# Counting a mask as 16-bit pairs read as 32-bit integers, with straight code and new task orders

**Profiler page.** The page is one execution under the profiler, slowest core; times in us unless marked ns, Lnnn a source line. Parts: engine busy times, 40 slices in busy tenths (PEclk is TensorE's granted clock), DMA queues, the critical chain, the costliest instruction groups (busy, mean ns, idle before and its releaser), DMA issues.

```text
span 246.4 us, 9293 instructions
## 1 busy us (share of the span) xinstructions
PE 235.1 (95%) x2823; PEld 189.8 (77%) x2827; DVE 227.5 (92%) x780; ACT 207.2 (84%) x572; POOL 123.3 (50%) x288
## 2 busy tenths in 40 slices
PE   7888999999999999999999999999999999999981
PEld 2545688888888888888878879888888889887770
DVE  4898999999999999999999999999999999978963
ACT  2489978989989988989989899989989899998730
POOL 0235352645555472655654473635555554743644
PEclk9999999999999999999999999999999999999998
DMA  7984000351303112131303113031311010000001
GB/s 214 335 328 132 1 3 3 94 188 45 108 25 109 44 52 96 33 106 43 108 21 98 51 43 106 21 108 47 106 32 39 23 47 3 23 24 4 21 23 48
DMA packets 10550, 18.20 MB, mean 74 GB/s; under 512 B 1296, under 2 KB 7696, under 8 KB 10512
## 3 DMA queue, kind: packets, MB, share of 16 engines
q1 hardware_dynamic: 10512, 17.73, 21.9%
HBM read 15.63 MB, written 2.10 MB: 72 GB/s over the span
## 4 chain that ended last, share of the span: by engine, by line
PE 91%; ACT 4%; issue 2%; DVE 1%; POOL 1%; ACTq 0%; DVEq 0%; POOLq 0%
PE ring L1355 44%; PE bx L1332 6%; PE bx L1285 6%; PE bx L1318 5%; PE bx L1264 4%; PE bx L1321 4%; PE bx L1199 3%; PE bx L1272 3%; PE bx L1216 3%; PE bx L1229 3%; PE ring L1403 3%; PE bx L1297 2%; PE bx L1253 2%; PE bx L1219 1%; ACT x_abs L817 1%
## 5 line engine op out<-in xcount | busy, mean ns | idle before, releaser
L1355 PE MATMUL ring<-hot,vh 128*128 128x128 bf16 (+9 forms) x768 | 115.0, 254 | 0.5
L1355 PE MATMUL ring<-hot,vl 128*128 128x128 bf16 (+9 forms) x768 | 115.4, 251 | 0.0
L1842 DVE SCALAR_TENSOR_TENSOR sums<-ring,sums 128x256 f32<-128x256 f32 (+10 forms) x240 | 98.6, 427 | 5.0 <-PE ring L1355 2.3
L1355 PEld LDWEIGHTS ring<-hot,vh 128*128 128x128 f16 (+1 forms) x768 | 60.8, 103 | 16.2 <-issue 6.6
L1355 PEld LDWEIGHTS ring<-hot,vl 128*128 128x128 f16 (+1 forms) x768 | 61.8, 102 | 3.7
L905 ACT COPY ring<-u_sb 128x192 f32<-128x192 f32 (+8 forms) x160 | 50.7, 366 | 11.6 <-DVE sums L1842 11.6
L663 POOL TENSOR_TENSOR vl<-vf,vh 128x384 f16<-128x384 f32 x32 | 31.1, 972 | 48.1 <-ACT vf L872 32.9
L902 ACT COPY ring<-u_sb 128x512 f32<-128x512 f32 (+1 forms) x80 | 43.9, 569 | 0.6 <-DVE sums L1842 0.5
L717 POOL TENSOR_TENSOR sums<-taken,sums 128x512 f32<-128x512 f32 x16 | 20.7, 1296 | 32.3 <-ACT taken L934 32.3
L823 ACT CAST maskT<-bx 128x512 bf16<-128x512 f32 x32 | 18.7, 596 | 13.6 <-PE bx L1199 13.6
L1817 DVE TENSOR_SCALAR hot<-slotT 128x944 bf16<-128x944 f16 (+6 forms) x112 | 28.4, 281 | 0.0
(11 more groups left out here) (122 smaller groups left out, 471.7 us busy)
## 6 DMA issues: line engine op xcount, KB each, us to landing
adj_sb<-adj SPq DMA_DIRECT2D x16, 512.0 KB, 3.6
x_sb<-x_pairs SPq DMA_DIRECT2D x16, 128.0 KB, 2.1
xT_sb<-xT SPq DMA_DIRECT2D x16, 128.0 KB, 2.1
x_all<-x SPq DMA_DIRECT2D x4, 512.0 KB, 8.2
out<-o_sb SPq DMA_DIRECT2D x16, 128.0 KB, 1.7
wts<-weights SPq DMA_DIRECT2D x1, 417.0 KB, 4.3
cst_general<-general SPq DMA_DIRECT2D x1, 256.0 KB, 5.1
cst_half<-half SPq DMA_DIRECT2D x1, 137.0 KB, 3.4
```

The lines of the kernel that those rows point to most:

```text
L1355: return eng.matmul(to if part == "main" else to[g * HT:g * HT + HT], values, selection, start=False, stop=final, skip_group_check=True)
L1842: eng.scalar_tensor_tensor(out=to, in0=view(pair, part, unit, piece), scalar=0.0, in1=to, op0=ALU.max, op1=ALU.add).then_inc(added[part], 1)
```

**Old kernel.**

| what | value |
|---|---|
| median of 3 | 248.34 us (247.84 to 248.62) |
| profiled execution: time, span | 248.31 us, 246.4 us |
| PE (TensorE) busy | 235.1 us, 95% |
| DVE (VectorE) busy | 227.5 us, 92% |
| ACT (ScalarE) busy | 207.2 us, 84% |
| POOL (GpSimd) busy | 123.3 us, 50% |
| chain that ended last | PE 91%, ACT 4%, issue 2%, DVE 1%, POOL 1% |

**Task.**

```python
mask = (adj > 0.0)                                # 32 x 256 x 256
h  = relu((x @ W1a)[:, :, None, :] + (x[:, :, None, :] - x[:, None, :, :]) @ W1b + b1)
hm = einsum('bjkh,bjk->bjh', h, mask)             # sum over the neighbours of each node
deg = sum(mask, -1)
out = layernorm(x + hm @ W2 + deg[..., None] * b2)
```

**Change tried.**

1. The mask holds 2.0 instead of 1.0 for a neighbour, as a 16-bit float. Its 1024 elements a partition are read as 512 integers of 32 bits, two neighbours in each, and summed in groups of 64. Two small operations then bring the two halves of each sum apart and add them (`pack_counts`, `unpack_counts`). The constant `before` is halved to make up for the 2.0.
2. The test of the six small slots writes them as slot-major, row-minor, so its innermost dimension is six neighbouring elements of the input and of the constant, where it was a repeated element.
3. `ranks` is split into `steps` and `ranks`.
4. `run` is straight code on all engines but PE, which keeps the loop (`run_in_loop`).
5. The order of the calls changes on VectorE, ScalarE, GpSimd and PE. On PE the split of `project` into two or three parts goes, and the gather of the second main unit moves ahead of the next body.

```diff
-            before=earlier + (MARK - OWN) * np.eye(P),
+            before=(earlier + (MARK - OWN) * np.eye(P)) / MASKED,
...
-                eng.tensor_scalar(mask[pair.side][:, :, :], adj_sb[pair.side][:, :, :], 0.0, None,
-                                  ALU.is_gt).then_inc(masked, 1)
+                eng.tensor_scalar(mask[pair.side][:, :, :], adj_sb[pair.side][:, :, :], 0.0, MASKED,
+                                  ALU.is_gt, ALU.mult).then_inc(masked, 1)
 
             def count_masks(pair):
                 eng.wait_ge(masked, pair.n + 1)
...
-                eng.tensor_reduce(counts[pair.side][:, :, :].rearrange("p g c -> p (g c)"),
-                                  mask[pair.side][:, :, :].rearrange("p c (k n) -> p (c k) n", k=NT), AX.X,
-                                  ALU.add).then_inc(counted, 1)
+                eng.tensor_reduce(pair_sums[:, :],
+                                  mask[pair.side][:, :, :].rearrange("p c n -> p (c n)").bitcast(I32)
+                                  .rearrange("p (c n) -> p c n", n=P // 2), AX.X,
+                                  ALU.add).then_inc(summed_pairs, 1)
+
+            def pack_counts(pair):
...
+                eng.tensor_scalar(packed[:, :], pair_sums[:, :], PACKED, None, ALU.mult).then_inc(packed_ready, 1)
+
+            def unpack_counts(pair):
...
+                halves = packed[:, :].bitcast(mybir.dt.uint16).rearrange("p (c two) -> p c two", two=2)
+                eng.tensor_tensor(counts[pair.side][:, :, :].rearrange("p g c -> p (g c)"), halves[:, :, 0],
+                                  halves[:, :, 1], ALU.add).then_inc(counted, 1)
...
                     eng.tensor_tensor(
-                        to.rearrange("p c (r s) -> p c r s", r=n),
-                        slots.unsqueeze(3).broadcast_to([P, TILES * NT, n, number]),
+                        to.rearrange("p c (s r) -> p c s r", r=n),
+                        slots.unsqueeze(2).broadcast_to([P, TILES * NT, number, n]),
...
         def run(eng, body, last=14, first=1):
+
+            for n in range(first, last):
+                body(Pair(0, n), lambda distance: 0 <= n + distance < PAIRS)
+
+        def run_in_loop(eng, body, last=14, first=1):
 
             for n in range(first, 4):
                 body(Pair(0, n), lambda distance: n + distance >= 0)
             with eng.Fori(2, 5) as i:
...
@@ (TensorE's body)
-                if has(-1):
-                    project(old, 2, 5)
-                if has(0):
-                    gather(pair, "main", 1, 0, 1)
-                if has(-1):
-                    project(old, 5, 6)
-                if has(0):
-                    gather(pair, "main", 1, 1, 4)
-                    gather(pair, "main", 2)
+                if has(0):
+                    gather(pair, "main", 2, 0, 3)
                 if has(1):
                     hidden_v(new)
+                if has(0):
+                    gather(pair, "main", 2, 3, 4)
...
                 if has(0):
-                    project(pair, 0, 2)
+                    project(pair)
+                if has(1):
+                    gather(new, "main", 1)
```

More of the change, by code:

```diff
@@ L45 @@
 EPS = 1e-5
+MASKED = 2.0
+PACKED = 2.0 ** -14
 P = 128
@@ L728, in body @@
             def body(pair, has=always):
[L729 to L734, removed]
-                if has(0):
-                    add_taken(pair, 0)
+                older, old, new, second = pair.at(-2), pair.at(-1), pair.at(1), pair.at(2)
                 if has(1):
@@ L739, in body @@
                     low_v(new, 1)
-                if has(0):
-                    residual(pair)
-                if has(1):
-                    degree_bias(new)
+                    residual(new)
+                if has(-2):
+                    scale(older)
                 if has(2):
@@ L746, in body @@
                     corrections(second)
+                if has(-1):
+                    moments(old)
+                    centre(old)
+                if has(1):
+                    add_taken(new, 0)
+                if has(2):
+                    degree_bias(second)
             eng.memset(zeros[:, :], 0.0).then_inc(zeros_set, 1)
@@ L753, in _ @@
             add_weights()
+            low_v(Pair(0, 0), 0)
+            low_v(Pair(0, 0), 1)
+            widen_ident()
+            degrees(Pair(0, 1))
+            corrections(Pair(0, 1))
             degree_bias(Pair(0, 0))
-            low_v(Pair(0, 0), 0)
+            degree_bias(Pair(0, 1))
+            add_taken(Pair(0, 0), 0)
             residual(Pair(0, 0))
             scale_outputs(0)
[L758 to L763, removed]
             low_v(Pair(0, 1), 0)
             low_v(Pair(0, 1), 1)
-            scale_outputs(1)
+            scale_inputs()
             degrees(Pair(0, 2))
             corrections(Pair(0, 2))
-            scale_inputs()
+            residual(Pair(0, 1))
+            scale_outputs(1)
+            add_taken(Pair(0, 1), 0)
+            degree_bias(Pair(0, 2))
             run(eng, body)
-            residual(Pair(0, 14))
-            scale(Pair(0, 11))
+            residual(Pair(0, 15))
             sum_beyond()
-            add_taken(Pair(0, 14), 0)
-            moments(Pair(0, 12))
-            centre(Pair(0, 12))
             low_v(Pair(0, 15), 0)
             low_v(Pair(0, 15), 1)
-            degree_bias(Pair(0, 15))
             add_taken(Pair(0, 15), 0)
+            scale(Pair(0, 12))
             moments(Pair(0, 13))
-            scale(Pair(0, 12))
             centre(Pair(0, 13))
-            residual(Pair(0, 15))
+            scale(Pair(0, 13))
             keep_sum()
-            scale(Pair(0, 13))
             moments(Pair(0, 14))
@@ L915, in seed_joint @@
                     v = u_sb[pair.side][:, :, 0:cap]
-                    last = eng.copy(joint_view(pair, piece),
-                                    v if slots == 1 else v.unsqueeze(3).broadcast_to([P, GROUPS, cap, slots]))
+                    to = joint_view(pair, piece)
+                    last = eng.copy(to if slots == 1 else to.rearrange("p c r s -> p c s r"),
+                                    v if slots == 1 else v.unsqueeze(2).broadcast_to([P, GROUPS, slots, cap]))
                 last.then_inc(seeded["main"], 1)
@@ L961, in body @@
                 elder, older, old, new = pair.at(-3), pair.at(-2), pair.at(-1), pair.at(1)
-                if has(-3):
-                    deviation(elder)
+                if has(0):
+                    copy_slots(pair, 0)
+                if has(-1):
+                    seed(old, "tail", 1)
+                if has(0):
+                    copy_slots(pair, 1)
+                if has(-2):
+                    clamp_small(older)
+                if has(0):
+                    copy_xs(pair)
+                if has(-1):
+                    seed(old, "main", 0)
+                    copy_permT(old)
                 if has(0):
@@ L973, in body @@
                     copy_y(older)
+                if has(-3):
+                    deviation(elder)
                 if has(-1):
@@ L987, in body @@
                     seed(pair, "tail", 0)
-                if has(1):
-                    copy_maskT(new, 0)
                 if has(-1):
@@ L992, in body @@
                 if has(1):
+                    copy_maskT(new, 0)
                     copy_maskT(new, 1)
@@ L1050, in _ @@
             seed_joint(Pair(0, 0))
[L1051 to L1057, removed]
-            run(eng, body, first=2)
-            deviation(Pair(0, 11))
+            run(eng, body, first=2)
+            copy_slots(Pair(0, 14), 0)
+            copy_slots(Pair(0, 14), 1)
+            seed(Pair(0, 13), "tail", 1)
+            clamp_small(Pair(0, 12))
+            copy_xs(Pair(0, 14))
+            seed(Pair(0, 13), "main", 0)
+            copy_permT(Pair(0, 13))
             seed(Pair(0, 13), "main", 1)
             take_out(Pair(0, 13), 0)
+            copy_u_tail(Pair(0, 14))
+            seed(Pair(0, 13), "main", 2)
             copy_u_main(Pair(0, 14))
-            seed(Pair(0, 13), "main", 2)
-            copy_u_tail(Pair(0, 14))
             copy_y(Pair(0, 12))
+            deviation(Pair(0, 11))
             seed(Pair(0, 13), "main", 3)
@@ L1091, in _ @@
             seed(Pair(0, 14), "main", 3)
+            seed(Pair(0, 14), "tail", 2)
+            seed(Pair(0, 14), "main", 4)
+            high_v(Pair(0, 15), 0)
+            high_v(Pair(0, 15), 1)
             full_v(Pair(0, 15), 0)
             full_v(Pair(0, 15), 1)
[L1094 to L1097, removed]
+            deviation(Pair(0, 12))
             seed(Pair(0, 14), "main", 5)
+            seed_joint(Pair(0, 14))
             seed(Pair(0, 15), "tail", 0)
-            seed_joint(Pair(0, 14))
             seed(Pair(0, 15), "tail", 1)
+            clamp_small(Pair(0, 14))
             seed(Pair(0, 15), "main", 0)
-            clamp_small(Pair(0, 14))
             copy_permT(Pair(0, 15))
@@ L1438, in body @@
                 if has(0):
```

(178 more changed lines are left out.)

194 lines of the change are left out of this document (89 added, 105 removed).

**Forecast.** The prediction took DVE as the true limit, with PE as full by its rows. Savings of 16 x 0.45 + 0.8 = 8 us of DVE, about 4.8 us reaching the end, gave 243.5 us, range 239.5 to 247.8.

**After the run.** The kernel now needs 1.1% more time.

The changed kernel takes 250.64 us (median of 4, 250.46 to 252.7) against 248.44 us before. The ratio is 1.0112, with a 95% interval of 1.0056 to 1.0168: it is slower by about 1%. The profiled execution has a span of 248.7 us, where the one before had 246.4 us.

What follows compares the result with a forecast made beforehand.

Steps and rivals of the forecast that it cites:

- DVE (VectorE) is the true limit, and PE (TensorE) hides waits: Mid-kernel, both engines are nearly full; PE's modelled busy time hides short waits for DVE, busy 19.93 of 20 us.
- The count saves 0.3 us a pair: On DVE, the mask's count falls from 1.12 to about 0.6 us; two new operations add 0.08 to 0.1 us each.
- The small-slot test saves 0.15 us a pair: On DVE, the test of 288 elements falls from 472 ns to about 0.3 us, 0.15 us less a pair.
- Three passages of the loop's end save 0.8 us: At the loop's end, one passage costs DVE 0.26 us of idle issue time; three are about 0.8 us.
- Somewhat over half of the 8 us, about 4.8 us, reaches the end: Latency in the first 20 and last 14 us, and PE's limit, let only about 4.8 us through.
- The way to the other side, PE waiting for the sums of the unsplit projection: PE has no waits to give and waits 0.2 us a pair or more, ending at about 251 us; slower: 0.11.
- The sum is 16 x 0.45 + 0.8 = 8 us of DVE: DVE's total saving: 0.45 us a pair from count and small-slot test, plus 0.8 us from the loop's end.

**Why the prediction was wrong.**

The prediction was 243.5 us and faster; the kernel took 250.64 us and was slower. The main cause is an operation that the prediction did not look at. The new order of VectorE puts the 4-element sum `rest` where GpSimd's add of the taken slots starts, and the new 8-element add of the two halves of the counts where GpSimd centres. Both have two inputs in SBUF, and each such operation that came in behind GpSimd's was held up until that was over (`rest` ended within 0.02 us of the add): in seven pairs `rest` took 1.25 us instead of 0.15 us, and these pairs took about 14.6 us instead of 13.4 us, 7 x 1.2 = 8.4 us. In each of the seven PE was idle for 0.84 to 0.87 us, 6.0 us in all; the list of waits puts 2.7 us of that down to PSUM banks that ScalarE had not seeded yet. With that one call moved by 2 us, to where GpSimd is idle, the kernel took 242.72 us.

- **DVE (VectorE) is the true limit, and PE (TensorE) hides waits.** This held in so far as pairs shrank from about 13.7 to 13.37 us once DVE had less to do and `rest`, as a reduction with one input, was not held up. How near PE is to its own limit at 13.37 us was not settled: its busy share is then 20.00 of 20 us, but so it was before. When the two halves of the counts were then added by a reduction too, `rest` came 0.08 us sooner in most pairs, and these stayed at 13.37 us, so DVE alone may no longer be the limit there.
- **The count saves 0.3 us a pair.** This held only where the counts are not held up. The reduction of the 512 integers keeps DVE for 0.59 us (104.84 to 105.43), as forecast, where that of 1024 took 1.12 us. The two new operations were put at 0.08 to 0.1 us each. The first came out so, at 0.07 to 0.11 us in the middle of the kernel. The second, the add of the two halves, kept DVE for 0.08 us in a free pair, one in which nothing was held up (121.30 to 121.38), and 0.42 us in one of the seven stalled pairs (106.52 to 106.94), so in those seven the three together took 1.12 us and saved nothing. With `rest` as a reduction with one input they took 0.93 us in most pairs, 0.2 us less than before.
- **The small-slot test saves 0.15 us a pair.** This held: its mean went from 472 to 299 ns.
- **Three passages of the loop's end save 0.8 us.** No run has the straight code by itself, so this term stays open.
- **Somewhat over half of the 8 us, about 4.8 us, reaches the end.** The size came out for the change without the stall of `rest`: with `rest` as a reduction in its new place the kernel took 242.95 us against 248.16 us before, 5.2 us less. That this is so near 4.8 us is in part luck, as the count then saved 0.2 us in most pairs and not the 0.3 us in the sum.
- **The way to the other side, PE waiting for the sums of the unsplit projection, was not what happened.** In the list of waits the projection's matmuls wait for the sums for 0.4 us, once, before as after. That this rival was priced at about 251 us, next to the 250.64 us measured, is chance.
- **What failed is the sum, "The sum is 16 x 0.45 + 0.8 = 8 us of DVE".** It took the moved operations at no change and the new ones at 0.08 to 0.1 us, without a term for what GpSimd does at the new place. What the runs showed in place of the nothing is 1.1 us for `rest` in seven pairs and up to 0.35 us for the counts. Before, `rest` took 0.152 to 0.164 us in all pairs, since it stood behind the mask, where GpSimd was idle. It was this good place that the change gave up. These lines of the kernel before, VectorE and then GpSimd, show the place in one pair:

```profile
110.84 0.16 DVE L1657 SCALAR_TENSOR_TENSOR rest<-least 128x4 bf16<-128x4 bf16 x1
```

```profile
108.14 1.30 POOL L717 TENSOR_TENSOR sums<-taken,sums 128x512 f32<-128x512 f32 x1 [1.50 <-ACT taken L934]
112.00 0.91 POOL L663 TENSOR_TENSOR vl<-vf,vh 128x384 f16<-128x384 f32 x1 [2.56 <-ACT vf L872]
```

Runs in both directions carry the cause. With `rest` moved into GpSimd's add in the kernel before, and nothing else, that kernel went from 248.16 to 256.97 us; with `rest` at that same place as a reduction with one input it took 248.22 us, as before. In the same add an operation of the same kind, with one of its inputs in PSUM, was not held up (0.41 us). And with the counts alone as a reduction, in the changed kernel, two stalls of `rest` were left of seven in the profiled execution and the median was 245.26 us: the hold-up ahead of `rest` is what pushes it behind the start of GpSimd's add in most of the pairs, and some hundredths of a microsecond decide in the others.

Why some pairs stall and others don't was not tried, but the trace of the changed kernel shows a step ahead of the counts. GpSimd's `mean`, on 4 elements, starts within 0.01 us of the first of two slot tests of VectorE in nine pairs of the middle. In the seven stalled pairs it takes 0.57 us and ends after both tests; in two free pairs it takes 0.34 us and ends after the first. In two more free pairs it starts 0.07 to 0.08 us ahead of them and takes 0.20 us. The centring follows it, and the counts take 0.50, 0.35 and 0.15 us in the three cases. So the hold-up seems to go both ways, and a tie between two starts seems to decide whether a pair stalls. That a stall leads to the next one is not shown.

**What to carry to other kernels.**

When an order of work changes, check each moved operation of VectorE with two inputs in SBUF against GpSimd's timeline at its new place; a tiny operation can take the whole of a large one's time. Look at an operation's minimum and maximum, not at its mean only: 150 and 1254 ns for the same 4 elements, with no wait shown, is a hold-up. If such an operation must stand there, a form with one input takes the wait away, at no cost here (0.15 us in either form), and moving it to where GpSimd is idle does the same. Then look at the operation behind it: when the counts got one input, the next operation with two was held up instead, 0.53 us where it had taken 0.41 us.

**What the runs showed of the hardware that was not expected.**

- The hold-up works on the smallest operations: in the changed kernel 4 elements a partition took 1.25 us beside an add of 512 elements on GpSimd, and ended within 0.02 us of it. It counts as busy time of VectorE, so the busy time went up by 2.4 us (227.5 to 229.9 us) although the work went down.
- It goes by inputs and not by tiles: the two inputs of `rest` are slices of one tile, and a reduction over that same tile, started inside the add, took 0.14 to 0.16 us in twelve pairs of twelve.
- A start 0.04 us behind GpSimd's is enough for the full wait (131.85 against 131.81 us, with the counts as a reduction), and a start 0.09 us ahead of it costs nothing (165.44 against 165.53 us, in the changed kernel, `rest` 0.15 us). In the first of these runs `rest` also went free with a start 0.02 us behind (187.62 against 187.60 us), so the profile's start times don't settle a tie this close.
- A reduction over 32-bit integers took nearly the time of one over as many 16-bit floats: 678 ns for 512 against 1210 ns for 1024, 1.3 and 1.2 ns an element. So reading two 16-bit numbers as one integer nearly halved it.
